# Chunk rows loaded one chunk sooner and prepared on GpSimd, in a gated delta recurrence with a mixture of experts

**Trace summary.** The page is one execution under the profiler, slowest core; times in us unless marked ns, Lnnn a source line. Parts: engine busy times, 40 slices in busy tenths (PEclk is TensorE's granted clock), DMA queues, the critical chain, the costliest instruction groups (busy, mean ns, idle before and its releaser), DMA issues.

```text
span 1291.5 us, 17716 instructions
## 1 busy us (share of the span) xinstructions
PE 946.7 (73%) x3773; PEld 686.2 (53%) x3774; DVE 1191.7 (92%) x3673; ACT 393.6 (30%) x1047; POOL 746.7 (58%) x830
## 2 busy tenths in 40 slices
PE   5888887000092899999999999999999912466763
PEld 2343333000072677777888787788777802345542
DVE  3799999998499999999999999999999999888992
ACT  3444444100030223222333232223223203355552
POOL 3765566277600666666666666666666665465663
PEclk9888889555587899999999999999999955677786
DMA  5665654563422555566666655566666334454432
GB/s 165 199 191 168 204 180 147 130 208 118 122 93 79 155 178 178 173 187 187 187 187 187 183 182 180 179 187 187 178 194 191 82 96 95 119 170 125 147 90 66
DMA packets 247253, 202.62 MB, mean 157 GB/s; under 512 B 141425, under 2 KB 225233, under 8 KB 247185
## 3 DMA queue, kind: packets, MB, share of 16 engines
q1 hardware_dynamic: 170146, 82.81, 24.6%
q10 hardware_dynamic: 70224, 100.49, 23.6%
q0 software_dynamic: 6816, 18.69, 4.3%
HBM read 139.42 MB, written 62.54 MB: 156 GB/s over the span
## 4 chain that ended last, share of the span: by engine, by line
DVE 69%; issue 17%; PE 4%; DMA 3%; SPq 2%; ACT 2%; another core or an unknown queue 1%; POOL 1%; DVEq 0%; POOLq 0%; ACTq 0%
DVE obh L1128 10%; DVE psB L1154 7%; DVE outer L1168 7%; DVE state L1187 6%; DVE psB L1176 6%; DVE ubuf L1154 5%; DVE prod_a L1145 4%; DVE prod_q L1181 3%; DVE psB L1164 2%; DVE prod_q L312 2%; PE psA L930 2%; DVE ubuf L1156 2%; DVE work L984 1%; DVE psB L1166 1%
## 5 line engine op out<-in xcount | busy, mean ns | idle before, releaser
L306 POOL TENSOR_TENSOR decayed<-state,rbh 128x256 f32<-128x256 f32 x200 | 145.8, 729 | 310.1 <-DVE state L1187 178.7
L862 PE MATMUL psA<-xgT,wts 128*128 128x256 f32 x1248 | 288.2, 388 | 36.4 <-ACT work L683 35.5
L874 PE MATMUL psF<-wts,work 128*128 128x256 f32 x1248 | 288.7, 384 | 3.5 <-ACT work L683 3.0
L862 PEld LDWEIGHTS psA<-xgT,wts 128*128 128x128 f32 x1248 | 236.5, 193 | 85.5 <-ACT work L683 40.4
L874 PEld LDWEIGHTS psF<-wts,work 128*128 128x128 f32 x1248 | 230.8, 190 | 49.7 <-issue 15.8
L323 POOL TENSOR_TENSOR prod_q<-state,rbh 128x512 f32<-128x512 f32 x175 | 223.4, 1277 | 0.0
L1128 DVE TENSOR_REDUCE obh<-prod_q 128x16 f32<-128x272 f32 x512 | 217.8, 426 | 0.0
L683 ACT ACTIVATE work<-psA,b_sb 128x256 f32<-128x256 f32 x312 | 129.9, 470 | 204.7 <-PE psA L862 149.8
L1145 DVE TENSOR_TENSOR prod_a<-state,psT 128x512 f32<-128x512 f32 x224 | 153.7, 686 | 13.2 <-remote 4.8
L694 ACT ACTIVATE work<-psF,work 128x256 f32<-128x256 f32 x78 | 36.9, 473 | 257.1 <-PE psF L876 257.1
L850 PE MATMUL psT<-ident,work 128*128 128x128 f32 x156 | 24.2, 279 | 105.5 <-DMA work<-xs_d 105.4
(11 more groups left out here) (166 smaller groups left out, 1471.7 us busy)
## 6 DMA issues: line engine op xcount, KB each, us to landing
wts<-in_L_ffn_W_dram ACTq DMA_DIRECT2D x78, 1024.0 KB
rec_d<-work SPq DMA_DIRECT2D x32, 640.0 KB
rbh<-rec_d SPq DMA_DIRECT2D x32, 640.0 KB
xs_d<-zero SPq DMA_DIRECT2D x26, 387.0 KB, 8.3
work<-xs_d ACTq DMA_DIRECT2D x39, 258.0 KB
wts<-y_d ACTq DMA_DIRECT2D x16, 512.0 KB, 5.3
x_acc<-in_L_attn_x_dram SPq DMA_DIRECT2D x32, 128.0 KB
og_d<-work SPq DMA_DIRECT2D x32, 128.0 KB, 7.9
```

The source lines that it names most:

```text
L306: eng.tensor_tensor(decayed[:, :, :], state[:, g % SR, :, :], over_v(rbh[:, u, 2 * n + 1, F_:F_ + HD]), ALU.mult).then_inc(s_dec, 1)
L862: mm = pe.matmul(psA[m // 2 % 2][:, m % 2 * MT:(m % 2 + 1) * MT], w1_sb[v][:, c, m * P:(m + 1) * P], xgT[:, c, :], start=(c == 0), stop=(c ...
L874: pe.matmul(psF[q][:, 0:D], hT[:, m, q * P:(q + 1) * P], w2_sb[v][:, m, :], start=(m == 0), stop=False)
```

**Old kernel.**

- median of 3 runs: 1285.74 us (1285.09 to 1288.67)
- the profiled execution's own time: 1293.3 us
- its span: 1291.5 us
- VectorE (DVE) busy: 1191.7 us, 92%
- TensorE (PE) busy: 946.7 us, 73%
- GpSimd (POOL) busy: 746.7 us, 58%
- ScalarE (ACT) busy: 393.6 us, 30%
- chain that ended last: DVE 69%, issue 17%, PE 4%, DMA 3%

**Reference program.**

```python
xn = _layernorm(x)
q = silu(xn @ Wq); k = l2_norm(silu(xn @ Wk)); v = xn @ Wv        # per head, HD = 16
log_f = log_sigmoid(xn @ Wf1 @ Wf2); gamma = -sigmoid(xn @ Wgamma)
a = k * gamma[..., None] * exp(log_f)
def step(S, inp):                                # S: 16 x 16 for each batch and head
    qt, kt, vt, at, gkt = inp
    S = S * exp(gkt)[..., None]
    sab = einsum('bhk,bhkv->bhv', at, S)
    S = S + kt[..., None] * (sab[..., None, :] + vt[..., None, :])
    return S, einsum('bhk,bhkv->bhv', qt, S)
_, o = scan(step, S0, seq)
o = o * sigmoid(xn @ Wog1 @ Wog2)
s = (normalized(o) * norm_w) @ Wo
g = silu(layernorm(sum over 2 of 8 experts of cw * (gelu(xn @ W1[e] + b1[e]) @ W2[e] + b2[e])))
out = x + s * g
```

**Patch.**

`rbh` holds three chunks instead of two, and each chunk's rows are loaded one chunk sooner. For chunks 8 to 31 the products of the preparation move to GpSimd, which does them for the next chunk after pairs 3, 4 and 5 of the current one, in three wide instructions counted by `s_pp`; VectorE keeps two copies and a reduction (`prepared_rows`). The operands that lived in PSUM from chunk 4 on now do so from chunk 7 on. In chunks without GpSimd's products, the row sum of two pairs ago moves from ahead of the new state's sum to behind it. The product of the two decays is kept in the first step's place, the two halves of `cross` and `pair` trade places, and the scatter plan's `PAIR_STEP` goes from 3.95 to 3.83.

```diff
-HOMED = 4
+RB = 3
 SHARED = 7
-PAIR_STEP = 3.95
+PAIR_STEP = 3.83
...
-        rbh = sb("rbh", [P, 2, RING, REC])
+        rbh = sb("rbh", [P, RB, RING, REC])
...
         def decay(eng, g):
-            n, u = g % NP, g // NP % 2
-            eng.tensor_tensor(decayed[:, :, :], state[:, g % SR, :, :], over_v(rbh[:, u, 2 * n + 1, F_:F_ + HD]),
+            n, u = g % NP, g // NP % RB
+            eng.tensor_tensor(decayed[:, :, :], state[:, g % SR, :, :], over_v(rbh[:, u, 2 * n, F_:F_ + HD]),
                               ALU.mult).then_inc(s_dec, 1)
...
             def next_chunk(c):
                 sp.wait_ge(s_o, (c + 1) * RING)
-                sp.wait_ge(s_recd[(c + 2) % RS], 16 * ((c + 2) // RS + 1))
-                load_chunk(c + 2, c % 2)
+                sp.wait_ge(s_recd[(c + RB) % RS], 16 * ((c + RB) // RS + 1))
+                load_chunk(c + RB, c % RB)
...
             def products(g):
                 c, n = g // NP, g % NP
                 pool.wait_ge(s_chain, g * CHAIN + 1)
-                if n == 0:
+                if n == 0 and c == SHARED:
                     pool.wait_ge(s_prep, prepared(c))
+                if n == 0 and c > SHARED:
+                    pool.wait_ge(s_pp, 3 * (c - SHARED))
                 decay(pool, g)
...
+            def prepare_part(c, part):
+
+                u, done = c % RB, 3 * (c - SHARED - 1)
+                rows = rbh[:, u, :, :].rearrange("p (n j) c -> p n (j c)", j=2)
+                wide = [P, NP, 2, HD]
+
+                def both(column):
+                    return rows[:, :, column:column + HD].unsqueeze(2).broadcast_to(wide)
+
+                qa = rows[:, :, Q_:Q_ + 4 * HD].rearrange("p n (s w) -> p n s w", s=2)[:, :, :, 0:HD]
+                fk = rows[:, :, F_:F_ + 2 * HD].rearrange("p n (s w) -> p n s w", s=2)
+                if part == 0:
+                    pool.wait_ge(s_rb[u], c // RB * 16 + 16)
+                    pool.tensor_tensor(cross.rearrange("p s n k -> p n s k"), qa, both(K_), ALU.mult).then_inc(s_pp, 1)
+                if part == 1:
+                    pool.wait_ge(s_pp, done + 1)
+                    pool.tensor_tensor(qa, qa, both(F_), ALU.mult).then_inc(s_pp, 1)
+                if part == 2:
+                    pool.wait_ge(s_pp, done + 2)
+                    pool.tensor_tensor(fk, fk, both(REC + F_), ALU.mult).then_inc(s_pp, 1)
...
+                if 3 <= g % NP < 6 and g // NP + 1 < NCH:
+                    prepare_part(g // NP + 1, g % NP - 3)
...
-                dve.tensor_tensor(home[:, :, 1, :] if c >= HOMED else a2, a2, f1, ALU.mult).then_inc(s_prep, 1)
+                dve.tensor_tensor(home[:, :, 1, :] if c >= SHARED else a2, a2, f1, ALU.mult).then_inc(s_prep, 1)
...
-                dve.tensor_tensor(f2_, f1, f2_, ALU.mult).then_inc(s_prep, 1)
+                dve.tensor_tensor(f1, f1, f2_, ALU.mult).then_inc(s_prep, 1)
...
+            def prepared_rows(c, u):
+                dve.wait_ge(s_pp, 3 * (c - SHARED))
+                dve.wait_ge(s_chain, c * NP * CHAIN)
+                dve.tensor_copy(home_a, rbh[:, u, :, A_:A_ + HD]).then_inc(s_prep, 1)
+                dve.tensor_copy(prod_a[:, :, :, :, HD].rearrange("p n j v -> p (n j) v"), rbh[:, u, :, V_:V_ + HD])\
+                    .then_inc(s_prep, 1)
+                dve.tensor_reduce(pair[:, :, :], cross[:, :, :, :], AX.X, ALU.add).then_inc(s_prep, 1)
                 dve.wait_ge(s_prep, prepared(c))
...
-                homed = g // NP >= HOMED
+                homed = g // NP >= SHARED
...
                 if not shared(g):
                     read_found(dve, g)
-                    if g > 1:
-                        sum_row(g - 2, 1)
...
                 dve.tensor_tensor(new, out1, outer[:, 1, :, :], ALU.add).then_inc(s_chain, 1)
+                if not shared(g) and g > 1:
+                    sum_row(g - 2, 1)
...
-                prepare(c, u)
+                if c <= SHARED:
+                    prepare(c, u)
+                else:
+                    prepared_rows(c, u)
```

More of the change, by code:

```diff
@@ L245, in build @@
         s_g2 = sem("s_g2")
-        s_rb = [sem(f"s_rb{n}") for n in range(2)]
+        s_rb = [sem(f"s_rb{n}") for n in range(RB)]
+        s_pp = sem("s_pp")
         s_prep = sem("s_prep")
@@ L294, in prepared @@
         def prepared(c):
-            return 8 * (c + 1) + max(0, c + 1 - HOMED)
+            return 8 * min(c + 1, SHARED + 1) + (c >= SHARED) + 3 * max(0, c - SHARED)
         def shared(g):
@@ L304, in decay @@
         def decay(eng, g):
-            n, u = g % NP, g // NP % 2
-            eng.tensor_tensor(decayed[:, :, :], state[:, g % SR, :, :], over_v(rbh[:, u, 2 * n + 1, F_:F_ + HD]),
+            n, u = g % NP, g // NP % RB
+            eng.tensor_tensor(decayed[:, :, :], state[:, g % SR, :, :], over_v(rbh[:, u, 2 * n, F_:F_ + HD]),
                               ALU.mult).then_inc(s_dec, 1)
         def read_left(eng, g):
-            n, u = (g - 1) % NP, (g - 1) // NP % 2
+            n, u = (g - 1) % NP, (g - 1) // NP % RB
             eng.tensor_tensor(prod_q[:, g % SR, 0, :, 0:HD], state[:, g % SR, :, :],
@@ L373, in next_chunk @@
                 sp.wait_ge(s_o, (c + 1) * RING)
-                sp.wait_ge(s_recd[(c + 2) % RS], 16 * ((c + 2) // RS + 1))
-                load_chunk(c + 2, c % 2)
+                sp.wait_ge(s_recd[(c + RB) % RS], 16 * ((c + RB) // RS + 1))
+                load_chunk(c + RB, c % RB)
             for n in range(NT):
                 spill(n)
-                if n < 2:
+                if n < RB:
                     sp.wait_ge(s_recd[n % RS], 16)
@@ L427, in _ @@
                     sp.wait_ge(s_o, (c + 1) * RING)
-                    if c + 2 < NCH:
-                        load_chunk(c + 2, c % 2)
+                    if c + RB < NCH:
+                        load_chunk(c + RB, c % RB)
                     store_chunk(c)
@@ L1101, in prepare @@
                 first = prepared(c - 1)
-                dve.tensor_tensor(cross[:, 0, :, :], a2, k1, ALU.mult).then_inc(s_prep, 1)
-                dve.tensor_tensor(cross[:, 1, :, :], q1, k1, ALU.mult).then_inc(s_prep, 1)
+                dve.tensor_tensor(cross[:, 1, :, :], a2, k1, ALU.mult).then_inc(s_prep, 1)
+                dve.tensor_tensor(cross[:, 0, :, :], q1, k1, ALU.mult).then_inc(s_prep, 1)
                 dve.tensor_copy(prod_a[:, :, :, :, HD].rearrange("p n j v -> p (n j) v"), rbh[:, u, :, V_:V_ + HD])\
@@ L1111, in prepare @@
                 dve.wait_ge(s_prep, first + 6)
-                dve.tensor_tensor(f2_, f1, f2_, ALU.mult).then_inc(s_prep, 1)
-                if c >= HOMED:
+                dve.tensor_tensor(f1, f1, f2_, ALU.mult).then_inc(s_prep, 1)
+                if c >= SHARED:
                     dve.tensor_copy(home[:, :, 0, :], a1).then_inc(s_prep, 1)
+                dve.wait_ge(s_prep, prepared(c))
+            def prepared_rows(c, u):
[5 more added lines that the diff above has]
+                dve.tensor_reduce(pair[:, :, :], cross[:, :, :, :], AX.X, ALU.add).then_inc(s_prep, 1)
                 dve.wait_ge(s_prep, prepared(c))
@@ L1130, in two_steps @@
             def two_steps(g, tile=None, out_tile=None):
-                n, u, par = g % NP, g // NP % 2, g % 2
-                homed = g // NP >= HOMED
+                n, u, par = g % NP, g // NP % RB, g % 2
+                homed = g // NP >= SHARED
                 old, new = state[:, g % SR, :, :], state[:, (g + 1) % SR, :, :]
@@ L1163, in two_steps @@
                 dve.wait_ge(s_chain, done + 3)
-                dve.scalar_tensor_tensor(out=u2, in0=u1, scalar=pair[:, 0, n:n + 1], in1=raw, op0=ALU.mult, op1=ALU.add)\
+                dve.scalar_tensor_tensor(out=u2, in0=u1, scalar=pair[:, 1, n:n + 1], in1=raw, op0=ALU.mult, op1=ALU.add)\
                     .then_inc(s_chain, 1)
@@ L1178, in two_steps @@
                     read_found(dve, g)
-                    if g > 1:
-                        sum_row(g - 2, 1)
-                dve.tensor_scalar(prod_q[:, g % SR, 1, :, HD], u1, pair[:, 1, n:n + 1], None, ALU.mult).then_inc(s_chain, 1)
+                dve.tensor_scalar(prod_q[:, g % SR, 1, :, HD], u1, pair[:, 0, n:n + 1], None, ALU.mult).then_inc(s_chain, 1)
                 if tile is not None:
@@ L1194, in chunk @@
             def chunk(c, u, slots=None, outs=None):
-                dve.wait_ge(s_rb[u], c // 2 * 16 + 16)
-                if c == HOMED:
+                dve.wait_ge(s_rb[u], c // RB * 16 + 16)
+                if c == SHARED:
                     dve.wait_ge(s_v, NT)
                     dve.wait_ge(s_gam, NT)
-                prepare(c, u)
+                if c <= SHARED:
+                    prepare(c, u)
+                else:
+                    prepared_rows(c, u)
                 for n in range(NP):
@@ L1222, in _ @@
             for c in range(NCH):
-                chunk(c, c % 2, HEAD + c * NP if c < 4 else None, (c - WOVEN) * NP if c >= WOVEN else None)
```

(1 more changed line is left out.)

**Forecast.** VectorE was taken to set the time from chunk 7 to the woven output stage. Savings of 22 + 4 + 2 = 28 us, less 2 us taken back, gave likeliest 1260 us, range 1254 to 1270 us.

**After the run.** New time over old: 0.9686, so faster.

| | before | after |
|---|---|---|
| median | 1287.2 us (4 runs, 1285.09 to 1289.22) | 1246.38 us (4 runs, 1244.15 to 1250.16) |
| ratio | | 0.9686, 95% interval 0.9656 to 0.9717 |
| span of the profiled execution | 1291.5 us | 1242.4 us |

A forecast was written before the change was run, and what follows sets the result against it.

The forecast's parts named there:

- chunks 4 to 6 give 4 us: Chunks 4 to 6, 24 pairs of 4.70 us: moved row sum and one wide reduction save 4 us together.
- The small terms in it: Chunks 4 to 6, per pair: moving the row sum saves 0.11 us, one wide reduction for two narrow about 0.05 us.
- The preparation: Chunks 8 to 31: three VectorE instructions, 0.9 us plus 0.15 us waits, save near 1.1 us per chunk; twenty chunks give 22 us.
- GpSimd's share: Three more GpSimd instructions per chunk, put at its decay's 0.73 us, stay hidden within pairs of 3.7 us.
- what was taken back for such contention: 2 us off the sum: two-SBUF-input products are held while GpSimd works, and new copies run beside its decay.
- The woven stage: Its four chunks, from chunk 28: only 2 us counted, since TensorE and ScalarE pace part of the pairs.
- The way to a slower kernel: Copies wait 2.1 us for GpSimd's decay and two reads in 24 chunks, each losing 1.0 us: 1306 us; chance slower 0.03.

**Why the forecast was right in its direction and too small.**

**Main cause of the size.** A part of the gain that the prediction did not count, 14 to 15 of 41 us, was idle time that went away. In chunks 4 and 5 (a chunk is 16 steps of the recurrence), while GpSimd scatters tokens, VectorE stood idle for up to 3.1 us at a time at instructions that wait for its own finished work, because the semaphore updates of that work came late. In the trace of before that is 23.6 us (chunks of 45.0 and 57.9 us, where the next took 39.7 us). Moving the pairs' operands in chunks 4 to 6 from PSUM to SBUF removed it. That move alone made the kernel before 15 us faster (1272.67 against 1287.64 us); taking it out of the changed kernel cost 14 us (1260.7 against 1246.38 us) and left 18.3 us of idle time in the trace of its slowest run. It works through GpSimd: beside VectorE's instructions with two SBUF inputs the scatters slow down, from one in 1.39 us to one in 1.60 us with that move alone. With the operands left in PSUM and the scatters spaced to one in 1.55 us by a small fill, the idle time was gone as well (chunks of 39.7 us, 1273.81 against 1294.47 us).

The later row sum, by itself, also made the kernel before 15 us faster (1272.8 us), with 5.9 us of idle time left in its trace. Its own savings are 8 us of these, so the idle time was smaller there too; but the kernel with 18.3 us of it had the later row sum as well, so the order of the instructions does not remove it.

**The step that failed: "chunks 4 to 6 give 4 us".** The small terms in it were right: 0.89 us a chunk for the later row sum, 0.58 us for the wide reduction and the saved copy, 1.45 us a chunk in the two traces, 4.3 us in three. The idle time was put at nothing. It stood in the profile of before, under VectorE's waits and in its busy time (67 of 87 us in the scatter stage), and the prediction took one undisturbed pair of chunk 6 as the measure of all three chunks.

**Chunks 0 to 3, not counted: 4.7 us.** The reorder acts there too. The product with two SBUF inputs had been running beside GpSimd's multiply at 0.69 us; a single-input row sum took its place in time, and the product fell to 0.42 us. With the reorder alone chunk 4 began 5.1 us sooner.

**The preparation: 1.1 us a chunk forecast, 0.74 us measured.** Moving the products of chunks 8 to 31 to GpSimd gave 14.8 us in the twenty chunks ahead of the woven stage (chunks 28 to 31, where the output tiles are finished between the pairs), not 22. Three instructions do stand where nine stood, and GpSimd's share (0.73 us each) is hidden, with no wait of VectorE of over 0.15 us from chunk 7 to chunk 27. But one of the two copies that VectorE keeps, that of the v rows from SBUF to SBUF, is held while GpSimd's decay runs: 0.81 us instead of 0.38. With that copy placed ahead of the decay a chunk took 30.57 instead of 30.90 us, which is 1.07 us less than before the change. So the 1.1 us were right for an undisturbed preparation, and the mis-sized term is what was taken back for such contention: 2 us in all, where it is 0.33 us in each chunk, 6.5 us over the twenty. The Trainium skill's page "GPSIMD Engine Reference" (Key points) says that GpSimd shares its SBUF interfaces with VectorE, with contention for VectorE's "2-port perf mode or with two SBUF inputs", and the Trainium skill's page "VectorE: DVE Perf Modes" (What auto-detection actually checks) puts a copy with source and destination in SBUF among the instructions that can take such a mode. By that rule, the traces agree: the copy into PSUM kept near its time beside the decay (0.49 against 0.41 us), the one into SBUF doubled.

**The woven stage: 2 us forecast, 1.7 us measured.** The prediction's reason held too: that stage is not VectorE's alone. With the copy of the v rows first, chunk 28 began 6.7 us sooner and the kernel's span ended only 0.8 us sooner, as VectorE's waits for TensorE's output product grew from 18.9 to 22.8 us and those for a load from 11.9 to 13.1 us.

**The way to a slower kernel** that the prediction named, that the copies wait for the decay and both products for the output rows, did not come: one copy was held by one instruction, for 0.43 us.

The terms that were forecast, with their right sizes, come to 14.8 + 4.3 + 1.7 = 20.8 us, less than the 26 us forecast. By its own terms the prediction was too high; that the gain was larger all the same is owed to what it left out. The traces add 4.7 us in chunks 0 to 3 and 23.6 us of idle time, 49.1 us in all. The medians show 41 us, as the profiled execution of before was 6 us above its median and the one after 2 us below.

**What stays open.** It is the semaphore's update that comes late, but what delays it is not shown. Nor is it shown why the amount differs so much (5.9 us in one kernel, 18.3 and 23.6 us in two others, at the same 1.39 to 1.40 us between scatters). One possible cause was not tested: the recording of the trace itself. GpSimd waits for 1024 updates from its 64 scatters; 283 to 453 of them are recorded in the three kernels with idle time, 947 to 966 in the five without. Where updates come late, most records of the scatters' updates are also missing, and every time in this case is that of a recorded execution. So it is not known whether an execution that is not recorded loses the same time.

**What to carry to other kernels.**

Before pricing a change by one clean period, compare the period's length over all stages: a stage whose chunks last 45 and 58 us where the next lasts 40 holds more than any instruction saved, and a change of the neighbours' pace may free it. When two engines work at the same time, it matters which instruction stands beside which: here a single-input reduction or a copy into PSUM kept within 0.08 us of its time beside GpSimd's work, while a product of two SBUF tensors (0.42 to 0.69 us) or a copy within SBUF (0.38 to 0.81 us) took up to twice its time. Work taken off the bounding engine just ahead of a stage with another limit is partly given back there.

**What was not expected of the hardware.**

- With indirect scatters issued by GpSimd at one in 1.39 us on average (1.27 us back to back), VectorE stood idle for up to 3.1 us at waits on its own finished work, 5.9 to 23.6 us in three kernels; at one in 1.55 to 1.61 us, in five kernels, there was none. Slowing GpSimd by 0.17 us a scatter made the whole kernel 1.6% faster, in recorded executions.
- Interference runs both ways: beside VectorE's instructions with two SBUF inputs a scatter takes up to 1.22 or 1.45 us instead of 0.96, and GpSimd's 0.73 us decay lengthens VectorE's copy within SBUF from 0.38 to 0.81 us.
- The kernels with much idle time vary more between runs: on one chip the kernel before took 1280.4 to 1296.0 us (7 runs), the changed kernel with its operands in PSUM from chunk 4 on 1256.5 to 1269.9 us (4 runs), and the kernel before with them in SBUF until chunk 7, without idle time, 1271.5 to 1273.9 us (4 runs).
